# First attention: each half of the value columns times two groups of queries in place of four

**Trace summary.** One profiled execution on the slowest core, in us unless ns is written; L12 is line 12 of the kernel. 1 busy time (PEld: TensorE's weight loads), 2 busy tenths in 40 slices (PEclk: granted clock), 3 DMA queues, 4 the chain that ended last, 5 costly groups with the idle time before them and its releaser, 6 DMA issues.

```text
span 803.0 us, 11108 instructions
## 1 busy us (share of the span) xinstructions
PE 687.6 (86%) x4071; PEld 597.5 (74%) x4071; DVE 511.4 (64%) x981; ACT 363.3 (45%) x728; POOL 281.2 (35%) x307
## 2 busy tenths in 40 slices
PE   4999959999999879998778998898997543899994
PEld 4998939999989667877745676675876333898994
DVE  5667656374746566888867837818537751586863
ACT  4455544345545466575633152042144211756661
POOL 0134453453635533314145420602301542044444
PEclk9999978999999999999998999998999855999998
DMA  7234494000000300000000000000200126335631
GB/s 266 91 132 126 131 265 57 1 1 1 1 1 1 124 8 1 1 0 0 1 0 1 1 1 0 1 0 0 78 1 1 60 111 231 136 122 197 221 122 61
DMA packets 26686, 51.30 MB, mean 64 GB/s; under 512 B 4930, under 2 KB 18898, under 8 KB 25362
## 3 DMA queue, kind: packets, MB, share of 16 engines
q1 hardware_dynamic: 23986, 40.74, 16.5%
q0 software_dynamic: 2656, 9.98, 3.4%
HBM read 36.52 MB, written 14.19 MB: 63 GB/s over the span
## 4 chain that ended last, share of the span: by engine, by line
PE 45%; issue 19%; POOL 16%; DVE 13%; ACT 2%; DMA 2%; SPq 1%; POOLq 0%; DVEq 0%; ACTq 0%
POOL a_lo L537 8%; PE ps L1537 8%; PE ps L1577 7%; PE ps L1521 6%; PE ps L1497 4%; PE ps L1362 4%; PE ps L1364 4%; PE ps L1363 4%; PE ps L1506 3%; DVE work L837 2%; POOL work L557 1%; DVE work_a L707 1%; POOL wff_lo L515 1%; DMA x_raw<-in_x 1%; DVE wbig L853 1%
## 5 line engine op out<-in xcount | busy, mean ns | idle before, releaser
L557 POOL TENSOR_TENSOR work<-work 128x384 f32<-128x384 f32 x56 | 54.8, 1002 | 160.1 <-DVE work L837 160.1
L537 POOL TENSOR_TENSOR a_lo<-work_b,a_hi 128x384 fp32r<-128x384 f32 x64 | 68.2, 1071 | 83.2 <-ACT a_hi L1179 83.2
L1537 PEld LDWEIGHTS ps<-wbig 128*128 128x128 f32 x512 | 62.0, 201 | 10.4 <-issue 8.9
L1537 PE MATMUL ps<-wbig 128*128 128x96 f32 x512 | 62.9, 285 | 7.5 <-DVE wbig L866 7.4
L1362 PE MATMUL ps<-wtok_hi,xa_hi 128*128 128x256 f32 x192 | 59.9, 312 | 10.1 <-DVE xa_lo L664 8.7
L1521 PEld LDWEIGHTS ps<-work 128*128 128x128 f32 x512 | 66.5, 203 | 2.4 <-issue 1.4
L1497 PE MATMUL ps<-work,w2q 128*128 128x384 f32 x160 | 58.0, 514 | 10.9 <-DVE work L837 7.1
L1187 ACT ACTIVATE work_b<-ps,vecs 128x384 f32<-128x384 f32 x64 | 37.2, 582 | 62.9 <-DVE work_b L792 28.7
L1521 PE MATMUL ps<-work 128*128 128x96 f32 x512 | 65.5, 284 | 0.0
L798 DVE TENSOR_TENSOR work_b<-work_b 128x384 f32<-128x384 f32 x60 | 38.9, 653 | 39.6 <-ACT work_b L1187 39.6
L837 DVE TENSOR_TENSOR work<-ps,const 128x384 f32<-128x384 f32 x112 | 53.9, 542 | 8.0 <-PE ps L1497 7.9
(11 more groups left out here) (233 smaller groups left out, 1860.1 us busy)
## 6 DMA issues: line engine op xcount, KB each, us to landing
xs<-zero_row SPq DMA_DIRECT2D x2, 3072.0 KB, 22.7
x_raw<-in_x SPq DMA_DIRECT2D x11, 512.0 KB, 3.7
w_even<-in_wexp SPq DMA_DIRECT2D x4, 1024.0 KB, 7.2
w_even<-in_wexp SPq DMA_DIRECT2D x8, 512.0 KB, 5.7
w_odd<-in_wexp SPq DMA_DIRECT2D x4, 1024.0 KB, 5.6
rest_rows<-xs SPq DMA_DIRECT2D x8, 387.0 KB, 3.5
xs_rows<-xs SPq DMA_DIRECT2D x8, 384.0 KB, 4.1
wtok_raw<-in_wtok SPq DMA_DIRECT2D x4, 512.0 KB, 5.9
```

The source lines that it names most:

```text
L537: nc.gpsimd.tensor_tensor(al[:, c % 4, :], accB[:, c % 4, :], ah[:, c % 4, :].bitcast(F32), ALU.subtract).then_inc(FB["lo_ready"], 1)
L557: ins = nc.gpsimd.tensor_tensor(dst, by_batch(tC[:, p % 2, a, :]), by_batch(tC[:, p % 2, b, :]), op)
L1537: ins = mm(ps[:, 4 + 2 * n + hp, b * 96:(b + 1) * 96], vC[:, 4 * q + b, hp * P:(hp + 1) * P], src, start=True, stop=True)
```

**Old kernel.**

| what | value |
|---|---|
| time, three runs | 804.11, 805.18, 812.35 us (median 805.18) |
| the profiled execution | 804.84 us |
| its span | 803.0 us |
| PE busy in the span | 687.6 us, 86% |
| PEld busy in the span | 597.5 us, 74% |
| L1537 matmuls (both attentions), busy | 62.9 us, 512 records, 128x96 |
| L1537 weight loads (both attentions), busy | 62.0 us, 512 records, 128x128 |
| L1537 on the chain that ended last | 8% of the span |
| L1537 matmuls between 270 and 414 us (first attention) | 31.41 us busy |
| mean granted TensorE clock | 0.942 |

**Reference program.**

```python
HEADS, hd = 16, 16                       # 256 columns; sequences of 24 positions, 64 of them
qkv = (x @ Wqkv.T).reshape(B, T, 3, H, hd).transpose(2, 0, 3, 1, 4)
q, k, v = qkv[0], qkv[1], qkv[2]
q = q * cos + _rotate_half(q) * sin
k = k * cos + _rotate_half(k) * sin
scores = jnp.einsum('bhqd,bhkd->bhqk', q, k) * scale
scores = jnp.where(allow[None, None], scores, -jnp.inf)
attn = jax.nn.softmax(scores, axis=-1)
y = jnp.einsum('bhqk,bhkd->bhqd', attn, v)     # the product that the change touches
y = y.transpose(0, 2, 1, 3).reshape(B, T, C)
return y @ Wproj.T + bproj
```

**Change tried.** For kind "C" the moving operand of the product is cut to the groups `2 * hp` and `2 * hp + 1`, 48 columns, which are written to the place in PSUM where they stood before. The number of matmuls, the loaded weights and all that ScalarE reads stay the same; the other 48 columns of each bank's part are not written. Kind "E" is as before.

```diff
                         for hp in range(2):
                             for b in range(4):
-                                src = sC[:, q].rearrange("p (b g) q -> p b g q", b=4)[:, b, :, 0:NPATCH]
-                                ins = mm(ps[:, 4 + 2 * n + hp, b * 96:(b + 1) * 96], vC[:, 4 * q + b, hp * P:(hp + 1) * P], src,
+                                g0, g1 = (2 * hp, 2 * hp + 2) if kind == "C" else (0, 4)
+                                src = sC[:, q].rearrange("p (b g) q -> p b g q", b=4)[:, b, g0:g1, 0:NPATCH]
+                                ins = mm(ps[:, 4 + 2 * n + hp, b * 96 + g0 * NPATCH:b * 96 + g1 * NPATCH], vC[:, 4 * q + b, hp * P:(hp + 1) * P], src,
                                          start=True, stop=True)
                         ins.then_inc(S["y_ps"], 1)
```

**After the run.** New time over old: 1.0141, so slower.

The kernel after takes 818.96 us in the median (817.31 to 821.08, four runs); the kernel before takes 807.1 us in the four runs compared with it (804.11 to 812.35). The ratio is 1.0141, with a 95% interval of 1.0078 to 1.0204. The prediction was 805.0 us; the strongest way to a slower end that it named came to 819 us.

What follows compares the result with a forecast made beforehand. TensorE's chain of products was taken to set the end where the change acts; stream saving 0, block ends 4 x 0.04 = 0.2 us, so 805.2 - 0.2 = 805.0 us, range 803.2 to 806.8 us.

Steps and rivals of the forecast that it cites:

- the strongest way to a slower end: First attention's batches: fewer columns empty the array, the granted clock falls in four of eight batches, 14 us, to 819 us; slower 0.04.
- The columns don't set the pace: Changed products: the weight load sets about 110 ns from 8 to 128 columns, so 48 save 0 in the stream.
- the end of a block: Last product of each of four blocks, whose end releases ScalarE's copies: may end 41 ns sooner, 4 x 0.04 = 0.2 us.
- The batches lie on the path to the end: Eight batches of 32 in four blocks, 30.8 us by the chain: whatever a product saves or loses shows at the end.
- PE stays free of gaps there, so I hold that unlikely: Batches of the changed product: without gaps in PE, a clock fall costing 14 us was held unlikely; slower by over 1%, 0.04.
- four of the eight batches: First attention: batches assumed to fall to the lower clock level, costing 4 x 3.6 = 14 us, to 819 us.
- The batch of 5.41 us that stood for the lower level: Batch following a wait of 4.3 us, taken as the example of the lower clock, priced at 3.6 us per batch.

**Why the prediction was wrong, and the main cause.**

**The main cause: with half of the columns streamed for each weight load, TensorE's clock was granted at 1.2 GHz in place of 2.4 in large parts of the first attention.** The stretch from its first scores to the second attention took 138.4 us in place of 123.9. (It has four blocks; a batch is 32 of the changed products, the variance is four products of 384 columns between two batches, the output product eight of 384 columns behind them.) When the same two groups of queries were streamed twice, so that every product had 96 columns again, the stretch took 126.3 us and the kernel 1.001 times the time of before (0.9962 to 1.0057), against 1.0141 (1.0078 to 1.0204) for the change. Over all the traces of the first three blocks of the first attention, the clock fell in or behind the batches in 8 of 9 blocks with 48 columns (three kernels' traces) and in none of 15 blocks with 96 or 72 columns (five traces; block 0's products stand in one run of 64).

**The columns don't set the pace: right.** The prediction read from products of 8, 96 and 128 columns that all follow each other in about 110 ns, took the weight load for what sets this pace, and concluded that 48 columns save nothing in the stream. A batch of 32 at full clock took 3.50 and 3.52 us with 48 columns (110 ns each) in place of 3.54 and 3.56. The variance products between two batches took 0.04 us more (1.36 for 1.32 us), so that 0.04 us per block is left, as the prediction forecast for the end of a block. All these products load 128x128 weights, so no run varies the load itself; that it is the load which paces them is argued from the columns that don't. The Trainium skill ("TensorE: Matmul & The Clock Gate", section "LDWEIGHTS (loading the stationary operand)") gives columns / 1.2 as the nanoseconds of a weight load, by which 128 columns come to an estimate of 107 ns. The pace of 110 ns fits it, while a single record of such a load is longer, 192 ns in the median in the kernel before.

**The batches lie on the path to the end: right, and that is why the loss showed in full.** Slower batches of the last block (16.4 us with the variance for 10.3) and slower output products behind them moved everything that follows.

**"PE stays free of gaps there, so I hold that unlikely": the step that failed.** The prediction named the lower clock as the strongest way to a slower end and priced it at 819 us, but gave slower by over 1% a chance of 0.04, because the engine had no idle time in the batches. Gapless is not enough. In the changed kernel the clock fell from 1.00 to 0.50 at 314 to 315 us, in the middle of a batch of 64, with PE busy 1.00 of 1.00 us. What the trace calls busy stayed the same while the columns fell to half, and the clock followed the columns: with 96 columns in the first block, and with 72 (7.32 us for the batch), it stayed at 1.00 there; with 48 it fell.

**What the price was made of came out otherwise, so that its meeting the measured 818.96 us is luck.** The prediction let four of the eight batches fall to the lower level, for 14 us, and took nothing else to be slowed. In fact 8.5 us of the loss stand in the last block, 4.4 us in block 0 and 1.7 in block 1, and more than half of it in products the change doesn't touch: the output products lost 2.64 + 1.69 + 2.35 us and the variance 1.37. A lowered clock is paid by whatever comes next. The batch of 5.41 us that stood for the lower level lost 1.9 us and not the 3.6 used in the sum, since the clock fell only 0.8 us behind its start and was back before its end.

**Two ways lead there.** In the last block TensorE waits 4.3 us, and the clock falls in this wait or right behind it in both kernels. With 96 columns it was back within the first batch (5.41 us, and 6.28 to 7.04 us in other traces); with 48 it stayed low through nearly all of the 21.6 us up to the end of the output product. When the wait was filled with products of 384 columns, the same block with 48 columns took 11.5 us. In block 0 there is no wait ahead, and the clock fell in the midst of the 48 columns. In block 1 it fell behind them, at the end of a wait of 1.1 us for ScalarE's copies, which the kernel before has as well and passes at 1.00. With 48 columns in blocks 0 to 2 alone the kernel took 817.31 us, ratio 1.0155.

**What stays open.** The parts don't add up by their whole times: 48 columns in the last block alone gave a ratio of 1.0026 (0.9983 to 1.0068) though its trace lost 8.6 us in that block. A trace shows one execution, and the point where the clock falls moves between them. The kernel before itself spreads from 803.47 to 814.36 us in 25 runs, 7 of them above 812 us; neither of its two traces is of such a run, so where it loses that time isn't shown. Columns alone don't decide either: in the second attention, which streams 96 columns in every kernel, the clock fell in batches behind very narrow products in the traces of all six edited kernels, the kernel after among them, and in neither trace of the kernel before. Which quantity the chip measures (columns streamed, columns written, filled cells, current) the runs don't tell apart.

**What to carry to other kernels.**

Before cutting the streamed columns of a matmul, compare its pace with that of a narrower one in the same trace: where both have the same pace, the cut saves nothing. Then ask what the columns did besides, for here a run of narrow products cost the clock even with TensorE busy throughout, and most where the clock had fallen around a wait just before them. Columns that nobody reads were free here (803.67 to 814.97 us with them, 803.47 to 814.36 without the change). Wide products in the wait ahead of narrow ones kept a block at full clock in one trace, though what the whole kernel gains by it isn't clear of the spread. Price a lowered clock over the wide products behind the narrow ones as well, and look at the granted clock by windows of 1 us: the busy share doesn't show it.

**What the runs showed of the hardware that was not expected.**

- The granted clock fell in the midst of a gapless batch of products with 48 columns and a 128x128 weight load each, and came back only after products of 384 columns had run (325 us, with the low level since 315 us). With the wait of the last block filled, it came back once in the midst of a batch of 48 columns (at about 385.6 us), behind four products of 384 columns.
- 96 columns are not safe either. The second attention streams 96 columns in every kernel here, and its batches behind products of 8 columns took 3.74 us in both traces of the kernel before. In the trace of the kernel after two of them took 5.37 us (at 535.05 and 590.73 us), with a granted clock of 0.50 from 537 to 539 us and PE busy throughout; each of the other five kernels' traces has at least one such batch of 5.37 to 7.00 us. In the trace with the two groups streamed twice they took 7.00 and 6.72 us. From its chain of waits:

```profile
579.14 0.54 PE ps L1615 x4
...
580.00 7.00 PE ps L1539 x32
...
611.85 6.49 PE ps L1539 x32
...
621.57 6.72 PE ps L1539 x32
```

  The batch at 611.85 us stands behind a wait, and took 5.41 us in the kernel before. The second attention and its counts of experts took 219.2 us there (416.79 to the last output product at 635.95) and 212.5 us in the kernel before (414.13 to 626.63). That is a spread of 7 us without any change of the code in it. The kernel after took 211.7 us (429.05 to 640.79), its two slow batches being made up for elsewhere, so that its loss of 14.5 us stands in the first attention alone. Whether the slow batches of the second attention are an after-effect of the edits or chance isn't shown, since neither trace of the kernel before is of one of its runs above 812 us.
